# One block for both parts of a transformer kernel, and the middle batch held as two halves of 64 features

## What was changed

Both parts are written into one block. The loads for the second part's first layer (weights, tables, scales, mask) are issued in the first round of the first part, and their splits, products and casts are put into rounds 3 to 8 of its engines; the buffers that this needs are set aside for the whole kernel, and the second part waits on semaphores of the first. `x_mid` and `h2_in` are laid out as two halves of 64 features, each half four tiles long, so that a partition's row of a shift is 64 features of four tiles, 1 KB. The shift of x itself (`shift_tokens`) is as before. The diff, cut:

```diff
+def halves(flat):
+    return flat.rearrange("p (h t d) -> p h t d", h=2, t=TILES)
+def by_tile(split):
+    return split.rearrange("p h t d -> p t h d")
+def shift_halves(sp, to, source, done):
+    sp.dma_start(to[:, 0, :, :], source[:, 0, :, :]).then_inc(done, 16)
+    sp.dma_start(to[1:P, 1, :, :], source[0:P - 1, 1, :, :]).then_inc(done, 16)
+    sp.dma_start(to[0:1, 1, 1:TILES, :], source[P - 1:P, 1, 0:TILES - 1, :]).then_inc(done, 16)
...
-            shift_tokens(sp, h2_in, x_mid, shifted)
+            shift_halves(sp, h2_in, x_mid, shifted)
...
-    x_mid = sb("x_mid", [P, TILES, P])
+    x_mid = sb("x_mid", [P, 2, TILES, P // 2])
...
-            nc.vector.tensor_tensor(x_mid[:, :, :], bank[:, OUT_AT, :].rearrange("p (t d) -> p t d", d=P), seq_tiles(work, n),
+            nc.vector.tensor_tensor(by_tile(x_mid[:, :, :, :]), bank[:, OUT_AT, :].rearrange("p (t h d) -> p t h d", t=TILES, h=2),
+                                    seq_tiles(work, n).rearrange("p t (h d) -> p t h d", h=2),
                                     ALU.add).then_inc(mid_done, 1)
...
-                last = nc.vector.bn_stats(stats[:, t, :], h2_in[:, t, :])
+                last = nc.vector.bn_stats(stats[:, t, :], h2_in[:, :, t, :])
...
-                last = nc.vector.tensor_scalar(h2[:, t, :], h2_in[:, t, :], mv[:, t, 0:1], rstd[:, t:t + 1], ALU.subtract, ALU.mult)
+                last = nc.vector.tensor_scalar(h2[:, t, :].rearrange("p (h d) -> p h d", h=2), h2_in[:, :, t, :], mv[:, t, 0:1], rstd[:, t:t + 1], ALU.subtract, ALU.mult)
...
-            nc.gpsimd.tensor_tensor(x_mid_b[:, :, :], x_mid[:, :, :], base, ALU.add).then_inc(mid_b_done, 1)
+            nc.gpsimd.tensor_tensor(x_mid_b[:, :, :].rearrange("p t (h d) -> p t h d", h=2), by_tile(x_mid[:, :, :, :]), base, ALU.add).then_inc(mid_b_done, 1)
...
@@ first part: SyncE, after the loads of the first four batches
+        load_local()
...
@@ first part: VectorE (ScalarE and GpSimd likewise, at rounds 3 to 6 and 4 to 7)
+        def split_local(s):
+            if s < 7:
+                dve.wait_ge(kept["attn_high"], s - 3)
+                part = slice((s - 4) * INNER, (s - 3) * INNER)
+                last = nc.vector.tensor_tensor(wqkv_parts[:, 1, part], wqkv_in[:, part], wqkv_parts[:, 0, part].bitcast(F32), ALU.subtract)
...
+            if 4 <= past <= 8:
+                split_local(past)
...
@@ second part: its start on SyncE
-        load_attention(0)
...
-        load_scales()
-        sp.dma_start(mask0, mask).then_inc(mask_in, 16)
-        load_feed(0)
+        wait_apart(sp, y_taken, STEPS, passed_sp)
+        load_small()
+        load_attention()
+        wait_apart(sp, ln_done, 16 * NB, passed_sp)
+        wait_apart(sp, base_stored, 16 * NB, passed_sp)
         step(0, 0)
-        load_small()
...
@@ program
+        block = ctx.enter_context(nc.Block())
         with ExitStack() as part:
-            global_attention(nc, part, bank, resid, work, ident, x, w_q, w_k, w_v, w_o, b2, identity)
+            global_attention(nc, block, part, ctx, bank, resid, work, ident, kept, x, w_q, w_k, w_v, w_o, b2, identity,
+                             wqkv, w1, q_scale, k_scale, tables, mask)
```

More of the change, by code:

```diff
@@ L76, in window_mask, with shift_tokens, global_attention @@
     return mask.reshape(P, SEQ)
-def global_attention(nc, ctx, bank, resid, work, ident, x, w_q, w_k, w_v, w_o, b2, identity):
+def halves(flat):
[6 more added lines that the diff above has]
+    sp.dma_start(to[0:1, 1, 1:TILES, :], source[P - 1:P, 1, 0:TILES - 1, :]).then_inc(done, 16)
+def shift_tokens(sp, to, source, done):
+    half = P // 2
+    sp.dma_start(to[:, :, 0:half], source[:, :, 0:half]).then_inc(done, 16)
+    sp.dma_start(to[1:P, :, half:P], source[0:P - 1, :, half:P]).then_inc(done, 16)
+    sp.dma_start(to[0:1, 1:TILES, half:P], source[P - 1:P, 0:TILES - 1, half:P]).then_inc(done, 16)
+def global_attention(nc, block, ctx, sems, bank, resid, work, ident, kept, x, w_q, w_k, w_v, w_o, b2, identity,
+                     wqkv, w1, q_scale, k_scale, tables, mask):
     def sb(name, shape, dt=F32):
@@ L85, in sem @@
     def sem(name):
-        return ctx.enter_context(nc.semaphore(name))
+        return sems.enter_context(nc.semaphore(name))
+    b2_last = sems.enter_context(nc.sbuf_tensor("b2_last", [P, P], F32))
+    stats = sems.enter_context(nc.sbuf_tensor("stats", [P, TILES, 6], F32))
+    mv = sems.enter_context(nc.sbuf_tensor("mv", [P, TILES, 2], F32))
+    var = sems.enter_context(nc.sbuf_tensor("var", [P, TILES], F32))
+    rstd = sems.enter_context(nc.sbuf_tensor("rstd", [P, TILES], F32))
+    tmp = sems.enter_context(nc.sbuf_tensor("tmp", [P, TILES], F32))
     wo_all = sb("wo_all", [P, PAIRS, P])
@@ L101, in global_attention @@
     zT = sb("zT", [P, SEQ])
[L102 to L109, removed]
+    table0 = sb("table0", [P, TILES, 2, 2, DH])
+    qk_scale = sb("qk_scale", [P, LAYERS, 2, 2, DH])
+    mask0 = sb("mask0", [P, SEQ])
+    x_sum = kept["late"][:, 0:2 * SEQ].rearrange("p (u c) -> p u c", u=2)
+    x_base = kept["late"][:, 2 * SEQ:3 * SEQ]
+    wqkv_in, wqkv_parts, w1_in, w1_parts = kept["wqkv_in"], kept["wqkv_parts"], kept["w1_in"], kept["w1_parts"]
+    table, mask_b, ident_b, x_slot_l = kept["table"], kept["mask_b"], kept["ident_b"], kept["x_slot"]
     const_loaded = sem("const_loaded")
@@ L128, in global_attention @@
     z_ready, z_taken = sem("z_ready"), sem("z_taken")
-    y_ready, y_taken = sem("y_ready"), sem("y_taken")
+    y_ready, y_taken = sem("y_ready"), kept["y_taken"]
     stats_ready, moments_ready = sem("stats_ready"), sem("moments_ready")
     chain = sem("chain")
-    tiles_normed, ln_done = sem("tiles_normed"), sem("ln_done")
-    b2_loaded, base_ready, base_stored = sem("b2_loaded"), sem("base_ready"), sem("base_stored")
+    tiles_normed, ln_done = sem("tiles_normed"), kept["ln_done"]
+    table_in, mask_in, scale_in, pad_ready, slot_ready = (sem(k) for k in ("table_in", "mask_in", "scale_in", "pad_ready", "slot_ready"))
+    b2_loaded, base_ready, base_stored = sem("b2_loaded"), sem("base_ready"), kept["base_stored"]
     passed_sp, passed_dve, passed_pool = sem("passed_sp"), sem("passed_dve"), sem("passed_pool")
     PROJ, HEADS_OUT = 6, 7
-    block = ctx.enter_context(nc.Block())
     LINKS = 1 + RSQRT_LINKS
@@ L161, in _, with load_local @@
         sp.dma_start(b2_last[:, :], b2[LAYERS - 1].partition_broadcast(P)).then_inc(b2_loaded, 16)
+        def load_local():
+            sp.dma_start(wqkv_in[:, :], wqkv[0]).then_inc(kept["attn_in"], 16)
+            sp.dma_start(table0[:, :, :, :, :].rearrange("p t a b d -> p t (a b d)"),
+                         tables.rearrange("(t p) a b d -> p t (a b d)", p=P)).then_inc(table_in, 16)
+            for l in range(LAYERS):
+                for i, w in enumerate((q_scale, k_scale)):
+                    sp.dma_start(qk_scale[:, l, 0, i, :], w[l].partition_broadcast(P)).then_inc(scale_in, 16)
+                    for half in range(2):
+                        sp.dma_start(qk_scale[:, l, 1, i, half * (DH // 2):(half + 1) * (DH // 2)],
+                                     w[l, (1 - half) * (DH // 2):(2 - half) * (DH // 2)].partition_broadcast(P)).then_inc(scale_in, 16)
+            sp.dma_start(mask0[:, :], mask).then_inc(mask_in, 16)
+            wait_apart(sp, pad_ready, 1, passed_sp)
+            for part in range(2):
+                sp.dma_start(w1_in[:, part, 0:HID], w1[0, :, part * HID:(part + 1) * HID]).then_inc(kept["feed_in"], 16)
         def store_norm(b, k):
@@ L176, in _ @@
                 load_x(2 * i + u + 2, u)
-        for b in range(NB - 4, NB):
+        for b in range(NB - 4, NB - 1):
             store_norm(b, b)
-        sp.wait_ge(ln_done, 16 * NB)
-        sp.wait_ge(base_stored, 16 * NB)
+        wait_apart(sp, slot_ready, 1, passed_sp)
+        wait_apart(sp, ln_done, 16 * (NB - 1), passed_sp)
+        shift_tokens(sp, x_slot_l, work[:, 0:TILES, :], kept["x_loaded"])
+        store_norm(NB - 1, NB - 1)
     @block.tensor
@@ L411, in tile_moments @@
             last.then_inc(moments_ready, 1)
+        def split_local(s):
[3 more added lines that the diff above has]
+                last = nc.vector.tensor_tensor(wqkv_parts[:, 1, part], wqkv_in[:, part], wqkv_parts[:, 0, part].bitcast(F32), ALU.subtract)
+                if s == 6:
+                    last.then_inc(kept["attn_split"], 1)
+            elif s == 7:
+                dve.wait_ge(kept["feed_high"], 1)
+                nc.vector.tensor_tensor(w1_parts[:, 1, :, :], w1_in[:, :, :], w1_parts[:, 0, :, :].bitcast(F32), ALU.subtract)\
+                    .then_inc(kept["feed_split"], 1)
+            else:
+                dve.wait_ge(mask_in, 16)
+                nc.vector.tensor_copy(mask_b[:, :], mask0[:, :])
+                nc.vector.tensor_copy(ident_b[:, :], ident[:, :])
         def step(i, s, past, more):
             n = ROUND * i + s
+            if 4 <= past <= 8:
+                split_local(past)
             row_max(n, 0)
```

(131 more changed lines are left out.)

15 lines of the change are left out of this document (3 added, 12 removed).

## What the kernel has to compute

```python
x = _layernorm(x + _L0_attn_ref(x, w_q, w_k, w_v, w_o))       # softmax over 512 keys, 16 heads
def shift_token(t):
    t1, t2 = jnp.split(t, 2, axis=-1)
    t2 = jnp.pad(t2, ((0, 0), (1, 0), (0, 0)))[:, :-1]
    return jnp.concatenate([t1, t2], axis=-1)
def _layer(x, ...):                                            # twice, with weights of its own
    h = shift_token(x)
    q, k, v = split(h @ wqkv); q = l2norm(q) * qs; k = l2norm(k) * ksc; q, k = rotary_xpos(q, k)
    x = x + local_attention(q, k, v) @ wo
    h = shift_token(x)                                         # the shift of the middle batch
    h = (h - mu) / jnp.sqrt(var + 1e-05) * lg + lb
    a, g = jnp.split(h @ w1 + b1, 2, axis=-1)
    return x + (a * gelu(g)) @ w2 + b2
x = _layernorm(x + _layer(_layer(x)))
```

## Where the time went without the edit

| what | value |
|---|---|
| time, median of 3 runs | 3523.85 us (3522.55 to 3526.09) |
| profiled execution | 3517.41 us, span 3515.6 us |
| granted clock of TensorE, mean | 0.963 |
| busy share: PE, DVE, ACT, POOL | 89%, 74%, 67%, 47% |
| idle time of PE before the products L1039 | 142.7 us, of it 139.0 us ended by the DMA v_mix<-v |
| DMA packets | 118,965, of them 79,346 under 512 B |
| issues of h_in<-x_mid | three to a batch (L839, L840, L841), 32 batches |

### One profiled run, no edit

How to read it: one execution, slowest core, us unless ns; L and a number is a source line. 1 busy time by engine, 2 the same in 40 slices (tenths; PEclk the granted TensorE clock), 3 DMA queues, 4 the chain that set the end, 5 groups by cost and what they waited for, 6 DMA issues and landing times. The chain is left out here.

```text
span 3515.6 us, 77939 instructions
## 1 busy us (share of the span) xinstructions
PE 3131.3 (89%) x25728; PEld 2208.3 (63%) x25728; DVE 2616.9 (74%) x4896; ACT 2358.1 (67%) x6102; POOL 1661.9 (47%) x2200
## 2 busy tenths in 40 slices
PE   7999999999999999999994788888888888888885
PEld 4666656666666666666662567666667666667664
DVE  5777777777777777777774688888888888888873
ACT  5666666666666666666662676777777777777773
POOL 2344434444444344444443655555555555555551
PEclk9999999999999999999996899999999999999997
DMA  3000000000000000000001111111111111111111
GB/s 86 1 10 10 4 8 10 10 9 3 11 10 10 2 10 11 10 1 7 7 7 47 32 31 31 31 33 33 33 32 25 38 43 42 45 43 32 42 42 29
DMA packets 118965, 81.30 MB, mean 23 GB/s; under 512 B 79346, under 2 KB 108060, under 8 KB 116636
## 3 DMA queue, kind: packets, MB, share of 16 engines
q1 hardware_dynamic: 118684, 77.80, 9.2%
HBM read 19.08 MB, written 8.39 MB: 8 GB/s over the span
## 5 line engine op out<-in xcount | busy, mean ns | idle before, releaser
L538 POOL TENSOR_SCALAR probs<-probs,rec 128x512 f32<-128x512 f32 x1024 | 695.3, 692 | 969.9 <-DVE rec L370 952.7
L491 ACT ACTIVATE probs<-bank,negmax 128x512 f32<-128x512 f32 x1024 | 693.2, 684 | 318.5 <-DVE negmax L365 296.5
L365 DVE TENSOR_REDUCE negmax<-bank 128x2 f32<-128x1024 f32 x512 | 623.2, 1217 | 370.4 <-PE bank L246 370.4
L255 PEld LDWEIGHTS bank<-ident,probs 128*128 128x128 f32 x4096 | 452.0, 141 | 224.5 <-issue 165.5
L255 PE MATMUL bank<-ident,probs 128*128 128x128 f32 x4096 | 573.3, 278 | 10.6 <-issue 8.6
L1571 POOL TENSOR_TENSOR rot<-rot,rot_sin 128x1024 f32<-128x1024 f32 x128 | 304.3, 2378 | 435.3 <-DVE rot_sin L1359 435.2
L273 PE MATMUL bank<-probsT,v 128*64 128x512 f32 x2048 | 496.8, 606 | 0.9 <-DVE x_sum L395 0.9
L1213 ACT ACTIVATE probs<-bank,negmax,q_norm 128x128 f32<-128x128 f32 x1024 | 454.5, 476 | 63.6 <-DVE negmax L1401 56.8
L246 PE MATMUL bank<-kT,qT 64*128 64x512 f32 x3072 | 464.4, 419 | 1.8 <-DVE kT L360 1.4
L485 ACT ACTIVATE probsT<-bank 128x512 f32<-128x512 f32 x512 | 305.7, 597 | 224.9 <-PE bank L255 224.8
L246 PEld LDWEIGHTS bank<-kT,qT 64*128 64x128 f32 x3072 | 266.9, 185 | 228.7 <-issue 117.8
(11 more groups left out here) (114 smaller groups left out, 5637.8 us busy)
## 6 DMA issues: line engine op xcount, KB each, us to landing
v_mix<-v SPq DMA_DIRECT2D x32, 512.0 KB, 4.6
v_mix<-v SPq DMA_DIRECT2D x32, 384.0 KB, 5.9
x_slot<-in_L_attn_x SPq DMA_DIRECT2D x16, 256.0 KB, 3.0
work<-in_L_attn_x SPq DMA_DIRECT2D x8, 512.0 KB, 7.4
work<-x_sum SPq DMA_DIRECT2D x16, 256.0 KB, 2.3
resid<-x_base SPq DMA_DIRECT2D x16, 256.0 KB, 2.1
x_slot<-work SPq DMA_DIRECT2D x32, 128.0 KB
h_in<-x_mid SPq DMA_DIRECT2D x32, 128.0 KB
```

Source lines behind the costliest of these rows:

```text
L255: last = nc.tensor.transpose(bank[:, 4 + h, k * P:(k + 1) * P], probs[:, t, h, k * P:(k + 1) * P], ident[:, :])
L365: nc.vector.tensor_reduce(negmax[:, t, :], bank[:, 2 * (t % 2):2 * (t % 2) + 2, :], AX_X, ALU.max, negate=True).then_inc(max_ready, 1)
L491: last = nc.scalar.activation(probs[:, t, h, :], bank[:, 2 * (t % 2) + h, :], ACT.Exp, bias=negmax[:, t, h:h + 1], accum_out=sums[:, t, h: ...
L538: nc.gpsimd.tensor_scalar(probs[:, t, h, :], probs[:, t, h, :], rec[:, t, h:h + 1], 1.0, ALU.mult, ALU.mult).then_inc(normed, 1)
```

## Timing with the edit

Run time went down by 3.0%.

The kernel after takes 3417.88 us (median of 4 runs, 3415.43 to 3422.01) where the kernel before took 3524.97 us beside it: a ratio of 0.9697, 95% interval 0.968 to 0.9714, or 107 us less. The forecast was 3331 us with a range of 3275 to 3395 us, so the side was right and the size was not: 107 us came of 193.

What follows compares the result with a forecast made beforehand. The prediction took TensorE's wait for the late copy of v, held up by the middle shift's issue, to bound the second part's step: 3524 - 160 (steps) - 38 (seam) + 5 (moved work) = 3331 us, range 3275 to 3395.

Steps and rivals of the forecast that it cites:

- the seam: Between first and second part: weights loaded and split beforehand let TensorE and GpSimd go on sooner, 38 us gained.
- What bounds the step: Second part, each step: the middle shift's last issue holds SyncE's queue 6.48 us, so TensorE waits 4.31 us for v.
- That the copy lands before TensorE asks for it: Second part, each step: the copy of v goes out about 5 us earlier, removing up to 4.31 us of idle time.
- 5 us a step: Second part, 32 batches: of 6.3 us removable per step, 5 us stays as gain, 160 us in all.
- Half clock: Second part, after TensorE's wait for v: clock 0.50 for 3.9 us; its removal gives about 2 us a batch.
- The 5 us charged: First part: splits and table products moved into it, where TensorE sets the pace, cost 5 us.

## Review

### Why the prediction was right in its direction and wrong in its size

The main cause of what was measured: the time fell by 107 us, 81 to 84 of them because the rows of 1 KB let SyncE issue the copy of v some 5.5 us earlier, and 23 from the seam (with the single block and the old rows of 256 B the kernel took 3499.0 us). It fell no further mainly because the norm of the shifted middle batch on VectorE now ran beside four products of GpSimd in each step, and TensorE waited 2.45 us for it. With nothing changed but the order of two VectorE calls, so that the norm ran ahead of those products, the kernel took 3349.2 us instead of 3417.9, the norm 1.12 us instead of 3.9. Part of these 69 us is not the change's doing, since TensorE had waited 1.33 us for that norm before it too.

- **What bounds the step.** The prediction said that a blocked issue of the middle shift makes the copy of v late, and that TensorE waits 4.31 us for it. Right. With one block but rows of 256 B the kernel took 3499.0 us and the wait was 4.4 us a step; with rows of 1 KB it was 1.1 us, and the third issue held the queue 1.16 us instead of 6.48.
- **That the copy lands before TensorE asks for it.** Nearly: it goes out about 5.5 us earlier, as forecast, but lands 8.3 us after its issue instead of 5.9. The reason is the shift of 127 partitions in front of it, which ran at 24 GB/s at a share of 0.07 of the 16 DMA engines, about one of them. Cut into 112 and 15 partitions, it let the copy land in 5.9 us. The page "DMA: Bandwidth & Descriptors" of the Trainium skill, section "Why a DMA increments its semaphore by 16 and not by 1", says that the number of engines is the largest number up to 16 that divides the slowest dimension that is not 1, on both sides of the copy, and names 127 partitions as a case of one. The trace agrees: a DMA share of 0.07. This miss cost little: with the copy in time the kernel took 3414.9 us, 3 us less, because TensorE then waited 1.25 us at the same products for ScalarE's copy of the transposed attention weights (probsT). So of the 4.31 us only some 3 were to be had by an earlier copy.
- **5 us a step.** This is the term that failed: 6.3 us to be had, less 1.3 us for small waits that VectorE's order of work would set. Measured are 47.5 less 45.0, or 2.5 us, 75 us in the 31 steps between the first and the last middle shift instead of 160. The prediction allowed for VectorE by its busy share; it did not ask which instruction would meet which once TensorE no longer waited. In one step of each trace: the wait for v fell from 4.31 to 1.18 us, and one of 0.24 us for ScalarE came, 2.9 us less; the wait for the norm grew from 1.33 to 2.45 us, 1.1 us back. The half clock after the first wait (4.4 us of TensorE's work, so 2.2 us lost) went, and half clock after the second (3.4 us, 1.7 us lost) came: 0.5 us less. Together 2.3 us; from one arrival of v to the next these steps took 48.0 and 46.0 us. In 12 of 29 steps the second half clock did not come, and the step took about 44.6 us.
- **Half clock.** That a wait of over 4 us is followed by half clock, and that the clock comes back once the wait is short, was right at its place: the products with v_mix now run at 1.00. That it would be gone from the step was wrong: behind the wait of 2.45 us for the norm it came back in 17 of 29 steps. With the norm ahead the mean granted clock of the whole run is 0.984, against 0.977 with the change and 0.963 before.
- **The seam.** Forecast were 38 us less 5 for the work moved, 33 us; one block alone gave 23.4 us. The 5 us charged are about right: the first part's last products stand 5.6 us later in the profiled run (1876.65 against 1871.04), though with the same first part other profiled runs had them from 1.6 us earlier to 5.8 us later. The 38 missed that SyncE, one queue for all, has 26 small loads and weights to issue before the second x, which cost TensorE a wait of 17.5 us. With the second x issued ahead of them the kernel took 3404.5 us, 13.4 us less; with the 23.4 that makes 37 us where 33 were forecast.

Why the norm is slow beside GpSimd: each of its four instructions takes 0.34 us in the kernel before, clear of GpSimd's products, and 1.08 us beside one of 1.0 us. The Trainium skill, page "SBUF — State Buffer", section "Who interferes with whom", says that a VectorE `tensor_scalar` in its two-port mode and a GpSimd instruction need the same pair of ports and that the second to start is blocked until the first is over. The trace agrees in the durations. Which mode the norm ran in no run here shows.

### What to carry to other kernels

When a long wait of the leading engine is taken away, lay the other engines' timelines of one step side by side and ask what will run beside what, above all VectorE beside GpSimd; a busy share does not show it. Here moving one small norm in front of a copy that waits for GpSimd was worth 69 us, about two thirds of what the change itself gave. And where a shift by one partition takes 127 partitions and a copy behind it is waited for, try a cut at a multiple of 16: with 112 and 15 the copy behind it landed in 5.9 us instead of 8.3, though the kernel as a whole gained only 3 us by it.

### What the runs showed that was not expected

- Rows four times as long made the shift of 127 partitions only 1.4 times as fast (17 and 24 GB/s); in both it ran on about one engine of 16 (shares of 0.08 and 0.07). What the longer rows freed was the queue: the issue behind it was held 6.48 us with 508 rows in front and 1.16 us with 127. Why the number of rows blocks it was not tried.
- Waits of nearly the same length, 2.39 to 2.46 us, were followed by half clock (for about 3.4 us) in 17 steps and by none in 12; waits of 1.1 to 1.7 us at the same place in the kernel before were followed by none. What decides between the 17 and the 12 stays open.
- Putting the copy of v in time gave 3 us alone and 10.5 us by the medians with the norm out of the way, and nothing in an ordinary step of the latter (42.4 us with and without). In both, TensorE waited about 1.3 us a step at the same products for ScalarE's probsT instead, where it had waited 0.3 us for it.
